# ScalarE measures six instead of four tiles of the third node group, and centres that group one tile further on

**Profiler page.** How to read it: one execution, slowest core, us unless ns; L and a number is a source line. 1 busy time by engine, 2 the same in 40 slices (tenths; PEclk the granted TensorE clock), 3 DMA queues, 4 the chain that set the end, 5 groups by cost and what they waited for, 6 DMA issues and landing times.

```text
span 199.2 us, 4693 instructions; the slowest of 8 cores (198.3 to 199.2 us)
## 1 busy us (share of the span) xinstructions
PE 193.1 (97%) x1710; PEld 171.9 (86%) x1710; DVE 166.5 (84%) x488; ACT 159.5 (80%) x366; POOL 23.7 (12%) x23
## 2 busy tenths in 40 slices
PE   8998999999999999999999999999999999999991
PEld 8997888888888888888888888888888888888871
DVE  0599989999999999999999999999999966015564
ACT  2788789898999999999999999999999800036653
POOL 1031922030300200030003000300210000000000
PEclk9999999999999999999999999999999999999998
DMA  5999999999999988986997689777550000000112
GB/s 123 213 355 328 401 298 327 314 337 329 306 280 296 336 283 270 294 303 235 308 314 263 253 290 313 266 271 247 211 211 5 0 0 3 0 0 30 53 53 79
DMA packets 7941, 43.80 MB, mean 220 GB/s; under 512 B 880, under 2 KB 1904, under 8 KB 3184
## 3 DMA queue, kind: packets, MB, share of 16 engines
q1 hardware_dynamic: 7776, 43.26, 66.3%
q10 hardware_dynamic: 144, 0.26, 0.5%
HBM read 42.47 MB, written 1.05 MB: 218 GB/s over the span
## 4 chain that ended last, share of the span: by engine, by line
PE 85%; DVE 7%; DMA 3%; issue 1%; ACT 1%; SPq 1%; DVEq 0%; ACTq 0%
PE acc L1069 28%; PE acc L1073 27%; PE acc L1071 27%; DMA x_own<-x_own_pairs 3%; DVE dot_out L718 3%; DVE arena L778 1%; PE acc L1102 1%; DVE arena L766 1%; DVE out_rows_sb L921 1%; SPq L388 1%; PE acc L1111 1%; PE acc L1114 1%; PE acc L1118 1%; DVE stats L678 0%; DVE x_plus L915 0%
## 5 line engine op out<-in xcount | busy, mean ns | idle before, releaser
L1069 PE MATMUL acc<-arena 128*128 128x257 f16 x512 | 139.1, 273 | 1.0 <-DVE arena L778 1.0
L1073 PE MATMUL acc<-arena 128*128 128x257 f16 x512 | 139.0, 273 | 0.0
L1071 PE MATMUL acc<-arena 128*128 128x257 f16 x512 | 137.5, 273 | 0.0
L778 DVE SCALAR_TENSOR_TENSOR arena<-r_bc,u_word,arena 128x1024 f32<-128x1024 f32 (+1 forms) x65 | 82.1, 1263 | 3.2 <-PE acc L1073 2.9
L475 ACT ACTIVATE arena<-arena 128x1024 bf16<-128x1024 int32 x64 | 66.4, 1042 | 0.0
L1069 PEld LDWEIGHTS acc<-arena 128*128 128x128 f16 x512 | 50.1, 98 | 7.9 <-DVE arena L778 1.8
L1073 PEld LDWEIGHTS acc<-arena 128*128 128x128 f16 x512 | 50.1, 98 | 6.2
L1071 PEld LDWEIGHTS acc<-arena 128*128 128x128 f16 x512 | 50.1, 98 | 6.2
L526 ACT ACTIVATE arena<-arena,value_scale 128x256 f16<-128x256 f32 x64 | 30.0, 495 | 2.9 <-DVE value_scale L747 2.8
L766 DVE SCALAR_TENSOR_TENSOR arena<-arena,value_scale 128x256 f16<-128x256 f32 x64 | 30.1, 481 | 0.7 <-ACT arena L526 0.7
L452 POOL TENSOR_TENSOR rstd<-var_eps,neg_half 128x8 f32<-128x8 f32 (+1 forms) x9 | 15.6, 1738 | 113.8 <-DVE var_eps L707 109.9
(11 more groups left out here) (73 smaller groups left out, 103.0 us busy)
## 6 DMA issues: line engine op xcount, KB each, us to landing
arena<-adj_columns SPq DMA_DIRECT2D x31, 1024.0 KB, 7.8
arena<-x_nodes SPq DMA_DIRECT2D x6, 1024.0 KB, 10.3
x_own<-x_own_pairs SPq DMA_DIRECT2D x4, 256.0 KB, 5.9
arena<-adj_columns SPq DMA_DIRECT2D x2, 512.0 KB, 9.3
arena<-x_nodes SPq DMA_DIRECT2D x2, 512.0 KB, 12.9
out_rows<-out_rows_sb SPq DMA_DIRECT2D x8, 128.0 KB, 1.7
score_sb<-w_columns_attn ACTq DMA_DIRECT2D x1, 258.0 KB, 5.6
w_sb<-w_rows SPq DMA_DIRECT2D x1, 256.0 KB, 8.0
```

The costliest lines, as they stand in the source:

```text
L778: nc.vector.scalar_tensor_tensor(out=word[:, j % WORD_RING, rows], in0=r_bc[:, rows], scalar=u_word[:, j:j + 1], in1=mask[:, j % MASK_RING ...
L1069: nc.tensor.matmul(sums, high, value_high, start=(j == 0), stop=False)
L1071: last = nc.tensor.matmul(sums, high, value_rest, start=False, stop=False)
L1073: last = nc.tensor.matmul(sums, rest, value_high, start=False, stop=(j == TILES - 1))
```

**Old kernel.**

| | before |
|---|---|
| median of 3 timed runs (lowest to highest) | 201.51 us (201.39 to 201.53) |
| span of the profiled execution, slowest core (all cores) | 199.2 us (198.3 to 199.2) |
| TensorE matmuls busy | 193.1 us (97%) |
| VectorE busy | 166.5 us (84%) |
| ScalarE busy | 159.5 us (80%) |
| L778 `weigh`, VectorE, one | 1263 ns |
| L678 statistics of a tile, VectorE, one | 418 ns |
| L489 and L495, mean and squares of a tile, ScalarE, one | 403 and 504 ns |
| L509 centring a tile, ScalarE, one | 495 ns |
| L475 mask, ScalarE, one | 1042 ns |

**Reference program.**

```python
h = jnp.maximum(_layernorm(x, axis=-1), 0.0)          # x: (8192, 256)
h = h @ W                                             # W: (256, 256)
s1, s2 = h @ a1, h @ a2
e = jax.nn.leaky_relu(s1[:, None] + s2[None, :], negative_slope=0.2)
e = jnp.where(adjacency > 0, e, -9e15)                # adjacency: (8192, 8192), int32
out = x + jax.nn.elu(jax.nn.softmax(e, axis=1) @ h)
```

**Modification.** Group 2 gets six tiles from ScalarE where it had four, so VectorE measures two; the added pair is measured by ScalarE at k = 4. The centring of group 2 begins at k = 4 in place of k = 3, in two batches of three and one of two. Other groups keep their tables.

```diff
-BY_ACT = (2,) + (4,) * (GROUPS - 1)
+BY_ACT = (2, 4, 6) + (4,) * (GROUPS - 3)
...
-        ACT_MEASURED_IN = (((),) * GROUP, ((), (), (0, 1), (2, 3), (), (), (), ())) \
+        ACT_MEASURED_IN = (((),) * GROUP, ((), (), (0, 1), (2, 3), (4, 5), (), (), ())) \
             + (((0,), (1,), (2,), (3,), (), (), (), ()),) * (GROUPS - 2)
-        MEASURED_IN = (((),) * GROUP, ((), (), (4, 5), (6, 7), (), (), (), ())) \
+        MEASURED_IN = (((),) * GROUP, ((), (), (6,), (7,), (), (), (), ())) \
             + (((4,), (5,), (6,), (7,), (), (), (), ()),) * (GROUPS - 2)
...
-        CENTRED_IN = ((), (), (), (0, 1), (2, 3), (4, 5), (6, 7), ())
+        CENTRED_IN = (((), (), (), (0, 1), (2, 3), (4, 5), (6, 7), ()),) \
+            + (((), (), (), (), (0, 1, 2), (3, 4, 5), (6, 7), ()),) \
+            + (((), (), (), (0, 1), (2, 3), (4, 5), (6, 7), ()),) * (GROUPS - 2)
...
-                        for i in CENTRED_IN[k]:
+                        for i in CENTRED_IN[g][k]:
                             centre(n, i)
```

**Predicted.** TensorE was taken to bound the kernel: a 1.9 us stall at tile 13 makes tile 15 about 1.85 us later, old wait included, and without slack 201.51 + 1.85 = 203.4 us, range 202.8 to 203.9.

**Effect.** Change in run time: +1.0%.

The kernel became slower: 203.53 us median (203.39 to 203.79) against 201.45 us (201.36 to 201.53) before, both of 4 runs. The ratio is 1.0104, with a 95% interval of 1.0092 to 1.0117, or 2.08 us more. The span of the profiled execution's slowest core went from 199.2 to 201.6 us.

The account below looks back on a forecast made before the run.

Parts of the forecast that it names:

- TensorE sets the end, with no slack behind tile 15: TensorE waits 0.19 us at tile 15 and hardly at all afterwards, so any later weight tile is paid in full.
- VectorE's relief: In group 1 VectorE loses two tile statistics and two aggregations; this can win back at most TensorE's 0.19 us wait.
- The norm step waits for ScalarE's squares: VectorE's norm step of group 2, ahead of tile 13's weights, idles some 3.4 us until ScalarE's squares end at 51.85.
- The sum up to tile 13: Squares at 51.85, then 1.4 us to `weigh` and 1.2 for weights: ready 54.4, wanted 52.48, a 1.9 us stall.
- Tile 15: Wanted at 59.7; last centring ends near 57.7, weights ready at 59.8, so it starts about 1.85 us later than before.
- ScalarE's price: The added pair gives ScalarE 1.79 us, the distance from 47.23 to 49.02 that two tiles take before the change.

**Why the prediction was right.**

The kernel took 203.53 us where 203.4 us was forecast; that is 2.08 us more than before where 1.85 us was forecast. The main cause of the 2.08 us: measuring two more tiles gives ScalarE 1.78 us (50.37 to 52.15) in a stretch in which it has no idle time, and VectorE stands idle 3.20 us for the last of those squares, ahead of the weights of tile 13. TensorE starts tile 13 2.04 us late and tile 15 another 0.18 us late, where it was 0.19 us late before; the difference, 2.03 us, arrives at the end.

The time scales of the two profiles are 0.33 us apart: `weigh` of tile 10, ahead of all that the change moves, starts at 41.14 before and at 41.47 after. "On the scale of before" below means that 0.33 us has been taken off. The single changes told of below were timed beside the kernel before, which took 201.36 us there.

Step by step:

- **TensorE sets the end, with no slack behind tile 15.** Right: from 62 to 180 us it is busy 118.0 of 118.0 us, before and after. VectorE's relief could win back 0.19 us at most and won nothing, since the 0.8 us that VectorE no longer works turned into waiting.
- **The norm step waits for ScalarE's squares.** The step was right and the trace shows it: 3.20 us of idle time, about 3.4 forecast. The Trainium skill says of the order ("PSUM — Partial Sum Buffer", section "Engine vs sequencer instructions"): ScalarE's and VectorE's queues are strict first-in, first-out. The trace agrees: `weigh` of tile 13, whose mask had been there since 42.6, started 1.24 us behind the norm step and not ahead of it. VectorE came to the norm step 0.57 us earlier than before and not 0.9 us earlier as forecast, on the scale of before; that cost nothing, as the squares landed last.
- **But that wait alone was not the whole reason.** With VectorE's norm step moved behind the weights of tile 13 the kernel took 204.03 us, and VectorE waited 3.64 us at the next instruction that needed ScalarE, the first dot. With the dots moved as well, nothing held tile 13, but TensorE was held 1.64 us at tile 15, for the last centrings: 202.89 us. So about 1.5 of the 2.1 us remained with that order too. That is the price of the added pair on a full ScalarE, whose last centring comes 1.46 us later; 0.6 us was the order. Orders that put ScalarE's masks behind its centrings, or the scores behind the weights of tile 15, were not tried.
- **The sum up to tile 13.** It came out within 0.15 us, though two of its terms missed by as much. Forecast: squares at 51.85, 1.4 us from the norm step to `weigh` of tile 13, 1.2 us for the weights, so ready at 54.4 where TensorE wants them at 52.48, a stall of 1.9 us. Measured on the profiled core: the norm step at 52.28 (51.95 on the scale of before), 1.24 us to `weigh` at 53.52, 1.34 us from there to TensorE's start at 54.86, where it wanted tile 13 at 52.81: held 2.05 us. So the squares came 0.1 us late, the 1.4 us was 0.16 us too much and the 1.2 us was 0.14 us too little; the last two cancel, and that is luck. The 1.34 us is `weigh` itself (1.27 us) and 0.07 us until the matmul starts.
- **Tile 15.** Here the time was nearly right for a wrong reason. The forecast had the last centring end near 57.7 and the weights that hang on it come 0.1 us too late; 0.18 us was measured. But on the scale of before the last centring ended 0.3 to 0.4 us earlier than forecast, and VectorE did not wait for it: from `weigh` of tile 13 (53.52) to that of tile 15 (58.98) it worked without idle time for 5.46 us, and TensorE needs 5.28 us for two tiles. The 0.18 us is that difference.
- **ScalarE's price.** Two tiles take 1.79 us before and 1.78 after. The Trainium skill ("ScalarE: Activation LUTs", section "What ACT_TABLE_LOAD costs") gives 186 ns + 0.833 ns an element for an activation with immediate operands and some 93 ns more with a pointer for the bias. For 256 columns an estimate from that is 399 and 492 ns; the trace has 403 and 504 ns, so it agrees. Each of them is followed here by a read of the accumulator, whose start lies 0.09 us ahead of the next instruction's.

The later centring did two things. By itself it costs: put alone into the kernel before, it gave 202.31 us, 0.95 us more than the kernel before, since VectorE's first dot waits 1.03 us for it and the second stands idle 0.32 us more. Together with the six measured tiles it saves: with six tiles measured and the centring left where it was the kernel took 205.32 us. The centrings then stand ahead of the squares that VectorE waits for, which makes that wait 0.8 us longer (4.00 us), and TensorE's clock was halved on some cores behind it.

**What to carry to other kernels.**

Before work is moved from one engine to another, look whether the receiver has idle time in that very stretch: here ScalarE's 80% over the span hid a stretch without any, and the engine that was relieved was not the one that set the end. When a wait is taken out of an in-order engine, look at once for the next instruction on it that depends on the same late producer; here the first dot stood 0.5 us behind the norm step and waited as long in its place. Count the piece from the waiting instruction to the bottleneck by distances between starts, the consumer's start included. And before times of two profiles are compared, find out from a row ahead of the change how far apart their scales are.

**What the runs showed of the hardware that was not expected.**

TensorE's granted clock fell at or behind the longest wait. With six tiles measured and the centring left where it was, TensorE stood still for 2.84 us; on cores 5, 6 and 7 the clock was then at half for 3.4 us (0.50 on core 7 from 55.73 to 59.14 us, against 1.00 in the stretches on either side), matmuls started 0.21 to 0.22 us apart and not 0.11, and these cores' spans were 202.8 to 203.5 us against 201.0 to 202.7 us on the five others. Those five had waits of 2.74 to 2.86 us too and show no such stretch. On core 7 TensorE had been at work again for 0.88 us when its clock fell. In the levels of the Trainium skill ("TensorE: Matmul & The Clock Gate", section "Part 1: The HAM clock gate (the "warmup" mystery)") this is 1.2 GHz in place of 2.4 GHz, which the doubled distance between starts agrees with.

It was no accident of one execution: in all four of that kernel three or four cores, not always the same ones, have a mean granted clock of 0.987 to 0.990 over the span. In the four of the changed kernel, where TensorE was held 2.04 us, one core in one execution has 0.990 and all others 0.994 or more. That the wait brings the clock down is argued from its place and from this comparison; no run varied the wait's length by itself, and why it happened on some cores and not on others stays open.
